# Graph block on one core: row numbers broadcast as bytes, maxima of the feed-forward weights taken in the stage of the segment maxima, and the wait for x plus bias moved to the loads that read it

### What does this kernel compute?

```python
xn = layernorm(x)
# graph attention: 4 heads of 64
xd = rmsnorm(xn) @ W_down;  xl = xd @ Wl;  xr = xd @ Wr
e  = (leaky_relu(xl[src] + xr[dst]) * att).sum(-1)       # one score per edge and head
p  = exp(e - segment_max(e, dst)[dst])
g  = segment_sum(p / segment_sum(p, dst)[dst] * xl[src], dst) @ W_up
# linear attention: 16 heads
q, k, v = phi(xn @ Wq + bq), phi(xn @ Wk + bk), xn @ Wv + bv
x  = x + g + (q @ (k.T @ v)) @ Wo + bo
# feed-forward; every weight matrix has one global scale, 448 * 6 / max|w|
h  = silu(q4(layernorm(x)) @ q4(gate).T) * (q4(layernorm(x)) @ q4(up).T)
out = x + q4(h) @ q4(down).T
```

### What was edited?

The local row numbers are stored and broadcast as unsigned bytes, numbers outside the chunk replaced by 200, and one load holds four groups instead of two. The maxima of the 24 weight tiles leave `score` for three places in `maxima`, with six buffers; the maximum over partitions goes to the start of `aggregate`, and quantisation starts three groups later. The wait for x plus bias goes from the end of `maxima` to the end of the loads in `aggregate`.

```diff
@@ prepare
-    k.local_rows = nc.dram_tensor("local_rows", (PB * P, TE), BF16, kind="Internal").ap()
+    k.local_rows = nc.dram_tensor("local_rows", (PB * P, TE), U8, kind="Internal").ap()
@@
-                    q.do(v.tensor_copy(local_b[:, :, :], local_t[:, :, :]))
-                    v.sem_inc(s_local, 2)
                     q.do(v.tensor_scalar(valid[:, :, :], local_t[:, :, :], 0.0, None, ALU.is_ge))
                     q.do(v.scalar_tensor_tensor(out=valid[:, :, :], in0=local_t[:, :, :], scalar=float(C), in1=valid[:, :, :],
                                                 op0=ALU.is_lt, op1=ALU.mult))
+                    q.do(v.scalar_tensor_tensor(out=near[:, :, :], in0=local_t[:, :, :], scalar=-200.0, in1=valid[:, :, :],
+                                                op0=ALU.add, op1=ALU.mult))
+                    q.do(v.tensor_scalar(local_b[:, :, :], near[:, :, :], 200.0, None, ALU.add))
+                    v.sem_inc(s_local, 2)
@@ score
-    GS, LB = 5, 2
+    GS, LB = 5, 4
-        local_bc = sb("local_bc", [C, 2, LB, GP * TE], BF16)
+        local_bc = sb("local_bc", [C, 2, LB, GP * TE], U8)
-                def peak(n):
-                    v.wait_ge(s_wt, 16 * (n + 1))
-                    v.tensor_reduce(k.w_max[:, n // 3, n % 3:n % 3 + 1], w_tile[:, :], AX.X, ALU.max,
-                                    apply_absolute_value=True).then_inc(s_wm, 1)
@@ maxima
+        NW, WS = 3 * NJ, 6
+        w_tile = sb("w_tile", [P, WS, 512])
@@ maxima, sync
+                for n in range(WS):
+                    sp.dma_start(w_tile[:, n, :], w_rows[n % 3][n // 3 * P:(n // 3 + 1) * P, :]).then_inc(s_wt[n], 16)
                 sp.dma_start(k.xb_rows[:, :], a["x"][:, :]).then_inc(k.s_xb, 16)
-                sp.wait_ge(k.s_xbo, 16)
+                for n in range(WS, NW):
+                    sp.wait_ge(s_wm, n - WS + 1)
+                    sp.dma_start(w_tile[:, n % WS, :], w_rows[n % 3][n // 3 * P:(n // 3 + 1) * P, :]).then_inc(s_wt[n % WS], 16)
@@ maxima, gpsimd
-                pool.wait_ge(s_wm, 1)
-                nc.gpsimd.partition_all_reduce(k.w_scale[:, 0, :], k.w_scale[:, 1, :], P, bass.bass_isa.ReduceOp.max)
@@ maxima, vector
-                v.tensor_reduce(k.w_scale[:, 1, :], k.w_max[:, :, :].rearrange("p j i -> p i j"), AX.X, ALU.max).then_inc(s_wm, 1)
+                def peaks(first, last):
+                    for n in range(first, last):
+                        v.wait_ge(s_wt[n % WS], 16 * (n // WS + 1))
+                        v.tensor_reduce(k.w_max[:, n // 3, n % 3:n % 3 + 1], w_tile[:, n % WS, :], AX.X, ALU.max,
+                                        apply_absolute_value=True).then_inc(s_wm, 1)
...
                 v.sem_inc(s_ends, 1)
+                peaks(0, 6)
...
                 v.sem_inc(s_m, 1)
+                peaks(6, 12)
                 v.wait_ge(s_cp, 4)
...
                 q.do(v.tensor_scalar(k.ext[:, :, EXTW - 1], last[:, 0:NPAIR], 0.0, None, ALU.mult))
+                peaks(12, NW)
+                v.wait_ge(s_wm, NW)
+                q.do(v.tensor_reduce(k.w_scale[:, 1, :], k.w_max[:, :, :].rearrange("p j i -> p i j"), AX.X, ALU.max))
@@ aggregate
+    LATE = 3
-    PLAN = sorted([(6 * (n // 2) + 7 + 3 * (n % 2), "w", n) for n in range(NW)] + ...)
+    PLAN = sorted([(6 * (n // 2) + LATE + 7 + 3 * (n % 2), "w", n) for n in range(NW)] + ...)
@@ aggregate, sync
-                        if g == 6 * m - 2:
+                        if g == 6 * m + LATE - 2:
                             load_pair(m)
...
+                sp.wait_ge(k.s_xbo, 16)
                 for c in range(2):
                     sp.dma_start(k.phi_c[:, c, :, :], k.phi_rows[:, :, C * c:C * c + C].rearrange("k p n -> p k n")).then_inc(k.s_phi[c], 16)
@@ aggregate, gpsimd
                 nc.gpsimd.memset(zeros[:, :], 0.0).then_inc(s_const, 1)
+                nc.gpsimd.partition_all_reduce(k.w_scale[:, 0, :], k.w_scale[:, 1, :], P, bass.bass_isa.ReduceOp.max
+                                               ).then_inc(s_max, 1)
@@ aggregate, vector
+                    m = (g - LATE) // 6
+                    if g == LATE:
+                        weight_scales()        # v.wait_ge(s_max, 1), then the five steps of before
+                    if 0 <= m < NP:
```

More of the change, by code:

```diff
@@ L11 @@
 BF16 = mybir.dt.bfloat16
+U8 = mybir.dt.uint8
 F32R = mybir.dt.float32r
@@ L222, in prepare @@
         local_t = S("local_t", [P, PB, TE])
-        local_b = S("local_b", [P, PB, TE], BF16)
+        local_b = S("local_b", [P, PB, TE], U8)
         valid = S("valid", [P, PB, TE])
+        near = key_t
         PAD = 64
@@ L716, in score @@
     xr_flat = xr_parts.rearrange("p c s w -> p (c s w)")
-    w_rows = weight_rows(a)
     w_dram = [a[name].rearrange("(k p) o -> p k o", p=P) for name in ("L0_mix_Wk", "L0_mix_Wv", "L0_mix_Wq")]
@@ L774, in score @@
         v_rows = sb("v_rows", [C, NC, P])
-        w_tile = k.w_peak
         ps_x = ps("ps_x", [P, 2, 2, 512])
@@ L798, in score @@
         s_tfree = sem("s_tfree")
-        s_wt = sem("s_wt")
-        s_wm = sem("s_wm")
         s_init = sem("s_init")
@@ L825, in load_weights @@
                     sp.dma_start(w_raw[:, i % 2, :, :], w_dram[role][:, :, j * P:(j + 1) * P]).then_inc(s_raw[i % 2], 16)
[L827 to L830, removed]
                 def keep_phi(t):
@@ L841, in _ @@
                 load_weights(1)
-                load_tile(0)
                 for g in range(max(LAST_G, DONE[-1]) + 7):
@@ L850, in _ @@
                             load_weights(i)
-                    for n in range(1, 3 * NJ):
-                        if g == 3 * n + 6:
-                            load_tile(n)
                     for t in Q_TILES:
@@ L1084, in _ @@
                             low(i)
-                    for n in range(3 * NJ):
-                        if g == 3 * n + 4:
-                            peak(n)
                 v.wait_ge(s_sc, NG)
@@ L1105, in maxima @@
         W = HEADS * TE
+        w_rows = weight_rows(a)
+        NW, WS = 3 * NJ, 6
+        w_tile = sb("w_tile", [P, WS, 512])
         peak_t = sb("peak_t", [P, PB, W])
@@ L1127, in maxima @@
         s_pad = sem("s_pad")
+        s_wt = [sem(f"s_wt{i}") for i in range(WS)]
         s_wm = sem("s_wm")
@@ L1341, in aggregate @@
     NP = NW // 2
-    PLAN = sorted([(6 * (n // 2) + 7 + 3 * (n % 2), "w", n) for n in range(NW)] + [(3 * i + 3, "m", i) for i in range(NM)])
+    LATE = 3
+    PLAN = sorted([(6 * (n // 2) + LATE + 7 + 3 * (n % 2), "w", n) for n in range(NW)] + [(3 * i + 3, "m", i) for i in range(NM)])
     with ExitStack() as ctx:
@@ L1395, in aggregate @@
         s_gtc = sem("s_gtc")
+        s_max = sem("s_max")
         order = {(what, i): n for n, (_, what, i) in enumerate(PLAN)}
@@ L1571, in _, with weight_scales @@
                 own = Steps(v, s_v)
[L1572 to L1576, removed]
+                def weight_scales():
+                    v.wait_ge(s_max, 1)
+                    own.do(v.reciprocal(k.w_scale[:, 3, :], k.w_scale[:, 0, :]))
+                    own.do(v.tensor_scalar(k.w_scale[:, 1, :], k.w_scale[:, 3, :], 2688.0, None, ALU.mult))
+                    own.do(v.tensor_scalar(k.w_scale[:, 2, :], k.w_scale[:, 1, :], 1.0 + 2.0 ** -22, None, ALU.mult))
+                    own.mark(v.reciprocal(k.w_scale[:, 3, :], k.w_scale[:, 1, :]))
+                    own.do(v.tensor_scalar(k.w_scale[:, 1, :], k.w_scale[:, 1, :], 1.0 / 6.0, None, ALU.mult))
                 v.wait_ge(s_const, 2)
@@ L1595, in _ @@
                     one_hot(g)
-                    m = g // 6
-                    if m < NP:
+                    m = (g - LATE) // 6
+                    if g == LATE:
+                        weight_scales()
+                    if 0 <= m < NP:
                         kind = m // 4
-                        if g % 6 == 0:
+                        if (g - LATE) % 6 == 0:
                             v.wait_ge(s_wt[m % 2], 16 * (m // 2 + 1))
                             quant.scales(w_pair[m % 2], k.w_scale[:, 1, kind:kind + 1])
-                        elif g % 6 == 1:
+                        elif (g - LATE) % 6 == 1:
                             quant.scaled(w_pair[m % 2], k.w_scale[:, 2, kind:kind + 1])
                             v.sem_inc(s_round, 1)
-                        elif g % 6 == 2:
+                        elif (g - LATE) % 6 == 2:
                             quant.step()
-                        elif g % 6 == 3:
+                        elif (g - LATE) % 6 == 3:
                             quant.push()
-                        elif g % 6 == 4:
+                        elif (g - LATE) % 6 == 4:
                             quant.pull()
```

### Where does the old version spend its time?

One profiled execution on the slowest core, in us unless ns is written; L12 is line 12 of the kernel. 1 busy time (PEld: TensorE's weight loads), 2 busy tenths in 40 slices (PEclk: granted clock), 3 DMA queues, 4 the chain that ended last, 5 costly groups with the idle time before them and its releaser, 6 DMA issues. The chain is left out here.

```text
span 1208.4 us, 16332 instructions
## 1 busy us (share of the span) xinstructions
PE 985.8 (82%) x5021; PEld 799.2 (66%) x5021; DVE 906.3 (75%) x1499; ACT 597.2 (49%) x1346; POOL 389.7 (32%) x383
## 2 busy tenths in 40 slices
PE   0587789999999989999622788888888999999933
PEld 0574789999999989999611577677673344444412
DVE  3797568878888777877863799999963478887893
ACT  0243456675766646656403587787661124332421
POOL 0212776777777777777102000000001000000000
PEclk9999889999999999999855899999997999999976
DMA  4301888889888788888689776665570313332222
GB/s 158 109 18 32 238 259 261 256 269 274 280 262 283 235 275 239 274 261 245 192 163 230 248 233 229 245 226 189 187 220 7 98 56 96 99 78 68 50 36 34
DMA packets 104079, 217.81 MB, mean 180 GB/s; under 512 B 21668, under 2 KB 54013, under 8 KB 103887
## 3 DMA queue, kind: packets, MB, share of 16 engines
q1 hardware_dynamic: 83951, 161.41, 39.7%
q0 software_dynamic: 18464, 53.79, 20.1%
q10 hardware_dynamic: 1584, 1.57, 0.4%
HBM read 156.83 MB, written 70.45 MB: 188 GB/s over the span
## 5 line engine op out<-in xcount | busy, mean ns | idle before, releaser
L872 POOL DMA_INDIRECT score_gath<-xl_rows,misc x324 | 344.5, 1063 | 114.2 <-issue 94.6
L1484 PE MATMUL agg_ps_o<-agg_gath,agg_hot 128*125 128x256 f32 x648 | 189.0, 428 | 39.9 <-DVE agg_hot L1589 39.3
L912 PE MATMUL score_ps_m<-x_hi,score_w_hi 128*128 128x416 f32 (+1 forms) x576 | 209.5, 364 | 1.8 <-DVE score_w_lo L1065 1.8
L913 PE MATMUL score_ps_m<-x_lo,score_w_hi 128*128 128x416 f32 (+1 forms) x576 | 204.6, 355 | 0.0
L914 PE MATMUL score_ps_m<-x_hi,score_w_lo 128*128 128x416 f32 (+1 forms) x576 | 204.2, 354 | 0.0
L1535 ACT ACTIVATE agg_gath<-agg_gath,prob 128x64 f32<-128x64 f32 x648 | 159.1, 337 | 27.0 <-DMA agg_gath<-edge_rows 27.0
L1046 DVE TENSOR_TENSOR score_zb<-score_gath,score_ps_x 128x1024 f32<-128x1024 f32 x81 | 98.6, 1218 | 71.7 <-PE score_ps_x L895 69.7
L1795 PE MATMUL fin_ps_y<-mix_w,phi_c 128*125 128x512 f32 x320 | 142.7, 599 | 3.7 <-DVEq L1905 2.8
L1484 PEld LDWEIGHTS agg_ps_o<-agg_gath,agg_hot 128*125 128x125 f32 x648 | 99.7, 193 | 63.4 <-issue 55.5
L1486 PE MATMUL agg_ps_o<-ext,agg_hot 128*125 128x18 f32 x324 | 119.3, 368 | 0.0
L1795 PEld LDWEIGHTS fin_ps_y<-mix_w,phi_c 128*125 128x125 f32 x320 | 60.5, 190 | 80.0 <-issue 74.8
(11 more groups left out here) (314 smaller groups left out, 1587.3 us busy)
## 6 DMA issues: line engine op xcount, KB each, us to landing
edge_rows<-score_gath SPq DMA_DIRECT2D x81, 520.0 KB, 3.9
agg_gath<-edge_rows SPq DMA_DIRECT2D x81, 520.0 KB, 3.7
score_local_bc<-local_rows SPq DMA_DIRECT2D x40, 250.0 KB
score_gath<-xl_rows,misc POOLq DMA_INDIRECT x324, 4.8
x_rows<-in_x SPq DMA_DIRECT2D x10, 500.0 KB
xb_rows<-in_x SPq DMA_DIRECT2D x1, 5000.0 KB, 17.6
xb_rows<-in_L_mix_bo POOLq DMA_DIRECT2D x1, 5000.0 KB, 37.2
phi_c<-phi_rows SPq DMA_DIRECT2D x10, 500.0 KB, 3.9
```

What stands on the lines that cost most here:

```text
L872: nc.gpsimd.indirect_dma_start(out=gath[:, g % GS, q, :], out_offset=None, in_=xl_rows, in_offset=bass.IndirectOffsetOnAxis(ap=src_idx[:, ...
L912: pe.matmul(acc, w_hi[:, i % 2, kk, :], x_hi[:, kk, cols], start=(kk == 0), stop=False)
L913: pe.matmul(acc, w_hi[:, i % 2, kk, :], x_lo[:, kk, cols], start=False, stop=False)
L1484: pe.matmul(o_flat[0:C, ds(cs[q] * HID, HID)], lhs.bitcast(F32), gath[:, g % GS, q, 0:HID], start=False, stop=False, skip_group_check=True)
```

### How fast was the old version?

| what | value |
|---|---|
| time, median of 3 runs | 1208.54 us (1204.15 to 1216.18) |
| profiled execution, its own time | 1210.22 us |
| its span in the profile | 1208.4 us |
| busy share: TensorE, VectorE, ScalarE, GpSimd | 82%, 75%, 49%, 32% |
| mean granted TensorE clock | 0.932 of full speed |
| maximum of a weight tile (L1069) | x24, median 680 ns |
| row numbers to 125 partitions | x40, 250.0 KB each |
| copy of x (5,000 KB), issue to landing | 17.6 us |
| bias added to it (5,000 KB), issue to landing | 37.2 us |
| chain that ended last | TensorE 18% of the span, VectorE 4%, ScalarE 1% |

### What was expected?

Three stages each had their own limit: TensorE in the scores, x plus bias landing in the maxima, VectorE's wait for the maximum in aggregation. Terms -6 +1 -2 +3 = -4 gave 1204 us, 8 in 10 between 1190 and 1220.

### Did it help?

The kernel now needs 0.52% more time.

| | before | after |
|---|---|---|
| time, median of 39 runs each | 1212.16 us (1203.8 to 1218.59) | 1217.10 us (1212.86 to 1224.06) |
| ratio after to before | | 1.0052, 95% interval [1.0039, 1.0065] |
| span of the profiled execution | 1208.4 us | 1215.2 us |
| stage of the maxima, start to end | 596.7 to 652.2, 55.5 us | 588.2 to 657.2, 69.0 us |
| from there to the first sums over nodes in `aggregate` | 250.2 us | 251.3 us |

The kernel is slower by half a per cent. The spans differ by 6.8 us, and the stages add up to it: 8.5 us gained ahead of the maxima, 13.5 us lost in them, 1.1 and 0.7 us lost behind them. The times divide at the first instruction of a stage on GpSimd or the sync engine, and at VectorE's first copy out of the sums.

The account below looks back on a forecast made before the run.

Parts of the forecast that it names:

- the account of the stage of the maxima: Stage of the maxima: GpSimd through near 645.5 us, VectorE last at 649 to 651 instead of 652.2; gives 2 us.
- 6 of the 9.5 us back, less 1 us: Score stage: byte row numbers recover 6 of TensorE's 9.5 us mask wait; two more VectorE steps cost 1 us.
- are hardly on the path: Score stage: TensorE is busy throughout, so removing 24 VectorE reductions (16.3 us) and their waits hardly matters.
- With wait and maximum gone from here, GpSimd is through near 645.5: End of the maxima: without the bias wait and maximum over partitions, GpSimd finishes near 645.5 us; before, busy until 650.1.
- ends last: Stage of the maxima: VectorE finishes last, at 649 to 651 us, with 12 reductions (8.2 us) after 637.4.
- The wait of 7 us for the maximum over partitions at the fourth group of edges: Aggregation: VectorE waits about 7 us there; three fewer groups without quantisation at the end give most of it back.
- Bias traffic now runs against the first edge loads: Start of aggregation: the bias addition competes with the first edge loads; 3 us charged.
- The strongest way to the other side: GpSimd's maximum takes 28 us beside the bias, VectorE stands still 15 to 18 us, time 1222 us; no separate chance.

### Why was the prediction wrong?

The forecast was 1204 us, a gain of 4 us; the median is 1217.1 against 1212.2 before and the ratio 1.0052 [1.0039, 1.0065], a loss. The step that failed is the account of the stage of the maxima, which was to end 2 us sooner for an unchanged start. The main cause is that this stage became 13.5 us longer (69.0 us against 55.5), more than the 8.5 us gained ahead of it. The addition of the bias, a DMA issued by GpSimd, fills the DMA engines alone (98.8% of their time) and holds the end of that stage. The change put weight loads into just that stretch.

- *"6 of the 9.5 us back, less 1 us"* for the row numbers: the mechanism held, and the size nearly did. With the bytes alone TensorE's wait for masks fell by 3.7 us, the score stage ended 4.6 us earlier and the kernel took 1206.1 us against 1210.1.
- *The 24 reductions "are hardly on the path" of the score stage*: wrong. With two-byte row numbers and only the weights moved, that stage still ended 7.8 us earlier (one profile each). TensorE's busy share of 100.00 of 100 us, on which the step rested, was one stretch of the stage, and a share of modelled ends. VectorE had stood 16.3 us waiting for those loads besides 16.3 us of reductions. Whether the gain is VectorE's time or the 6.3 MB less to load was not separated; that TensorE's wait for masks fell too, from 9.5 to 4.5 us, speaks for a part of the loads.
- *"With wait and maximum gone from here, GpSimd is through near 645.5"*: the first of two errors on the stage of the maxima. GpSimd's subtractions did end early, at 636.5, but its DRAIN at the block's end lasted 20.2 us, to the landing of the bias (652.1). With all 24 weight loads issued ahead of the copy of x VectorE was done at 633.2 and the stage still ended at 655.6; GpSimd's DRAIN (26.2 us) was all that ran. Taking a wait from the sync engine took nothing from the engine that had issued the DMA, and with that wait put back the time was 1217.1 us again.
- *VectorE "ends last", "at 649 to 651"*, in a stage that was assumed to start at 596.7: the second error. VectorE did end last, but the term was mis-sized: it was done 68.5 us after the stage's start, not 52 to 54. The prediction had the loads share the DMA engines with the bias, but no price for the share: one load of 256 KB in 3.5 to 4.4 us while the bias ran, and a bias that took 41.1 us instead of 37.2. With the last twelve loads left out the kernel took 1209.1 us, 8 us less. That is more than the whole loss of 5 us.
- *The wait of 7 us for the maximum over partitions at the fourth group of edges*: it was 0.64 us. The 16.2 us of idle time behind its record were taken for time until its result could be used. The result was there when the record ended, 10.1 us after the instruction before it. GpSimd itself was late for its next instruction: in the kernel before by 4.8 us past its input and 16.2 us past that record, with the bytes alone by 3.4 us and 16.05 us. So it does seem held for some 16 us behind the record, but why stays open.
- *"Bias traffic now runs against the first edge loads"*: it did not, as the bias was in before the aggregation began; the aggregation lost 1.1 us against the 3 charged. Where the bias was really moved into it, the aggregation lost 34.6 us and the kernel took 1232.0 us. The DRAIN that the prediction missed is what kept the change from this.

That the time came out only 13 us from the forecast is in part luck: the gain ahead of the stage was 8.5 us where 5 were forecast, which hid some of the loss in it. The strongest way to the other side, 1222 us, came near in the number but not in the cause: it had VectorE stand still for 15 to 18 us at the fourth group of edges.

The Trainium skill, "DMA: Bandwidth & Descriptors", section "Queues, rings and completion order", says that each DMA engine goes round-robin between the queue rows that have work, a packet at a time. By that rule a queue of costly packets takes more of the engines' time than its bytes suggest. The trace agrees as far as the shares go: beside the weight loads the bias queue had 941 packets, 3.73 MB and 76.9% of the time, the sync engine's 1,337 packets, 2.45 MB and 26.2%. Whether the engines took turns packet by packet, no run here shows.

The same page, section "SWDGE vs HWDGE vs iDMA", says that accumulation during a DMA can be issued from GpSimd only; no run here shows that, and by it the addition cannot be handed to the sync engine's queue as it stands.

### What carries over to other kernels?

Before moving a wait for a DMA, look at who else waits for it: the engine that issued it may do so at the end of its block, in an instruction that the busy times do not count, and only the records at the block's line show it. Before putting loads into a stretch in which the engines look idle, read the DMA share of that stretch and which queue fills it; here it was 0.91 for the stage before the change, and the loads put there cost in two ways, in their own slow arrival and in the delay of the DMA that held the stage. And a transfer that moves out from under a barrier can cost more where it lands: of the two places tried for the bias, the stage that had little else to load was the cheaper, 1217.1 us against 1232.0. Not tried was the copy of x issued ahead of the six loads, or the weight maxima put where neither the score stage nor the bias needs the DMA engines.

### What did the runs show of the hardware that was not expected?

- GpSimd's DRAIN at the end of a block lasted until the DMA that it had issued had landed, in each of the seven kernels that issue the bias in that stage (11.2 to 26.2 us), while the sync engine's took 7 to 363 ns, in the kernel with all loads ahead 0.4 us with its own copy of 5 MB issued 0.6 us before. In the kernel that issues the bias later GpSimd's took 4.7 us and ended with its own two subtractions.
- Adding 5 MB to memory by DMA took 98.8% of the time of 16 engines at 144 GB/s (36.3 to 37.3 us from issue to landing where no loads ran beside it); the plain copy of the same 5 MB landed in 17.6 us.
- Beside such an addition another queue can all but stop: 0.53 MB in 32 us (17 GB/s), in a load that without the addition ran at 118 GB/s.
